# An attention and expert kernel: context sum copied earlier, zeros by transfers, two tiles of tapped queries, keys written by group

**Trace summary.** How to read it: one execution, slowest core, us unless ns; L and a number is a source line. 1 busy time by engine, 2 the same in 40 slices (tenths; PEclk the granted TensorE clock), 3 DMA queues, 4 the chain that set the end, 5 groups by cost and what they waited for, 6 DMA issues and landing times.

```text
span 424.8 us, 7581 instructions
## 1 busy us (share of the span) xinstructions
PE 333.4 (78%) x2127; PEld 270.1 (64%) x2127; DVE 272.8 (64%) x947; ACT 200.2 (47%) x624; POOL 188.2 (44%) x331
## 2 busy tenths in 40 slices
PE   2659788595999999999999999610279897979910
PEld 2448436373777887778778877510269897979910
DVE  0999745844478898989999976658614232323317
ACT  1069356273577775767676777101025442524500
POOL 3026610832133443444444422321377777777730
PEclk9969869887799999999999999655559998989975
DMA  7777003186222121221111120010028874855137
GB/s 215 179 259 245 2 24 106 42 254 191 67 80 83 56 57 57 57 57 56 49 51 52 48 81 0 1 52 2 6 75 254 270 235 155 272 169 171 56 102 219
DMA packets 55107, 46.80 MB, mean 110 GB/s; under 512 B 7663, under 2 KB 44575, under 8 KB 54943
## 3 DMA queue, kind: packets, MB, share of 16 engines
q1 hardware_dynamic: 50126, 39.94, 30.7%
q0 software_dynamic: 2560, 5.25, 4.2%
q10 hardware_dynamic: 2384, 1.18, 1.1%
HBM read 32.07 MB, written 13.11 MB: 106 GB/s over the span
## 4 chain that ended last, share of the span: by engine, by line
PE 55%; DVE 15%; POOL 10%; DMA 8%; issue 6%; SPq 3%; ACT 1%; DVEq 1%; ACTq 0%; POOLq 0%
PE bank L1194 12%; PE bank L1212 11%; POOL x L625 7%; PE bank L1200 6%; DMA ys_d<-eh_all,dest 4%; PE bank L1377 3%; PE bank L1193 3%; POOL ys_d L631 3%; PE bank L1247 3%; PE bank L1181 3%; PE bank L1369 3%; SPq L367 2%; PE bank L1270 2%; DVE pre L848 2%; DVE xn L1007 2%
## 5 line engine op out<-in xcount | busy, mean ns | idle before, releaser
L664 ACT ACTIVATE p<-bank,room 128x128 f32<-128x128 f32 x256 | 73.0, 368 | 28.2 <-DVE room L875 27.1
L767 ACT ACTIVATE room<-bank,b 128x154 f32<-128x154 f32 x128 | 39.3, 390 | 74.4 <-PE bank L1369 74.4
L1194 PE MATMUL bank<-eh_all,pre 128*128 128x512 f32 x128 | 68.9, 621 | 0.0
L1212 PEld LDWEIGHTS bank<-vv,pT 128*128 128x128 f32 x512 | 63.5, 195 | 0.0
L1212 PE MATMUL bank<-vv,pT 128*128 128x9 f32 x512 | 62.3, 249 | 0.0
L1200 PEld LDWEIGHTS bank<-ident,p 128*128 128x128 f32 x256 | 33.1, 145 | 34.5 <-issue 34.0
L658 ACT ACTIVATE pT<-bank 128x512 f32<-128x512 f32 x64 | 38.4, 601 | 35.1 <-PE bank L1200 34.8
L872 DVE TENSOR_REDUCE room<-bank 128x4 f32<-128x512 f32 x64 | 43.9, 686 | 14.3 <-PE bank L1194 12.8
L625 POOL DMA_INDIRECT x<-xn_d,tok x40 | 38.7, 967 | 18.6 <-issue 10.7
L631 POOL DMA_INDIRECT ys_d<-eh_all,dest x40 | 39.3, 982 | 13.2 <-issue 10.1
L546 POOL TENSOR_TENSOR room<-vv,room 128x128 f32<-128x128 f32 x16 | 6.5, 406 | 85.7 <-ACT room L668 85.7
(11 more groups left out here) (216 smaller groups left out, 571.9 us busy)
## 6 DMA issues: line engine op xcount, KB each, us to landing
w1r<-in_w SPq DMA_DIRECT2D x32, 256.0 KB, 3.8
w2r<-in_w SPq DMA_DIRECT2D x32, 256.0 KB, 3.5
kd<-pre SPq DMA_DIRECT2D x12, 256.0 KB, 3.6
eh_all<-kd SPq DMA_DIRECT2D x64, 48.0 KB
qd<-pre SPq DMA_DIRECT2D x16, 192.0 KB, 2.1
pre<-qd SPq DMA_DIRECT2D x64, 48.0 KB
ys_d<-ohcol SPq DMA_DIRECT2D x8, 256.0 KB, 3.0
pre<-ys_d SPq DMA_DIRECT2D x8, 256.0 KB, 5.7
```

The source lines that it names most:

```text
L664: ins = act.activation(p[hg % 2][:, hh, :], bank[2 + hg % 2][:, hh * T:(hh + 1) * T], ACT.Exp, bias=nm[u][:, h:h + 1])
L767: ins = act.activation(he[u % 2][:, c, :], bank[2 * (u % 2) + c // 2][:, (c % 2) * CAP:(c % 2 + 1) * CAP], ACT.Gelu, bias=b1[:, e, c:c + 1])
L1194: pe.matmul(bank[2 + hg % 2][:], qs[u][:, hg, :], kbd[u][:, :, hg, :], start=False, stop=True).then_inc(s["c_conv"], 1)
L1212: ins = pe.matmul(bank[6][:, h * (HD + 1):(h + 1) * (HD + 1)], pT[g % 2][:, hh, :], vv[:, (c - 3) // HG, h, :], start=True, stop=True)
```

**Timings so far.**

- time, median of 3 runs: 426.16 us (425.92 to 426.80)
- profiled execution, its own time: 426.92 us
- its span: 424.8 us
- PE / DVE / ACT / POOL busy: 78% / 64% / 47% / 44%
- 46.98 to 54.58 us: PE, DVE, POOL busy; PE clock: 4.54, 7.60, 5.32 us; 0.72
- 81.8 to 103 us: PE, DVE busy; DMA share: 14.89 of 21.2 us, 9.57; 0.74
- 103 to 117 us: PE busy; PE clock: 13.43 of 14 us; 0.69
- 128 to 139 us: PE busy; PE clock: 11.00 of 11 us; 1.00
- SyncE issues the nine later key writes (L367): from 87.11 us, over 10.23 us
- HBM traffic: 32.07 MB read, 13.11 MB written

**Computes.**

```python
# B=16 batches, T=128 rows, D=128, H=16 heads of 8, E=32 experts, F=512
def xattn(x, hist, ...):                      # x is layer-normalised
    q, k, v = x @ Wq, x @ Wk, x @ Wv          # per head
    attn = q @ k.T * scale
    eh = gelu(ln(hist @ hist_W + hist_b))     # (16, 128, 256)
    aw = softmax(gelu(eh @ ctx_W1 + ctx_b1) @ ctx_W2 + ctx_b2, axis=1)
    cc = sum(eh * aw, axis=1)                 # context sum, one row of 256 per batch
    kp = gelu(ln(cc @ kg_W1 + kg_b1)) @ kg_W2 + kg_b2
    kernels = softmax(kp.reshape(B, H, 9))    # a 3x3 kernel per batch and head
    attn = conv3x3(where(mask, 0, attn), kernels)      # depthwise, padding 1
    p = softmax(where(mask, -inf, attn))
    return (p @ v) @ proj_W + proj_b
x = x + tanh(g_xattn) * xattn(layernorm(x), ctx)
x = x + tanh(g_ffn) * moe(layernorm(x))       # top 2 of 32 experts, gelu, capacity 154
```

**Modification.** The context sum is copied out of its bank after the first 8 of the 16 normalisations of x, and the other 8, their transposes and their row copies move into the chain behind it. The zeros of `qs` and of the key tile (`eh_all`) are written by ten transfers of 256 KB each from a tile of zeros, on SyncE's queue, instead of by GpSimd; SyncE waits for all of them before attention. GpSimd adds the projection's bias to x batch by batch within the attention loop, instead of for all batches ahead of it. There are two tiles `qtap`, used in turn, so the taps of a batch wait for the store of the batch before the last. The keys of batches 4 to 15 are written in three groups, one in each of the first three batches of the loop, instead of all ahead of it.

```diff
-        qtap = flat[:, FREE + 1024:FREE + 1024 + SHIFT3 * T].rearrange("p (k t) -> p k t", k=SHIFT3)
+        qtap = [flat[:, FREE + 1024:FREE + 1024 + SHIFT3 * T].rearrange("p (k t) -> p k t", k=SHIFT3),
+                in_room("causal", [128, SHIFT3, T])]
...
             def put_queries(b):
                 sp.wait_ge(s["c_qt"], 3 * b + 3)
-                sp.dma_start(qd[b].rearrange("k p t -> p k t"), qtap).then_inc(s["st_qd"], 16)
+                sp.dma_start(qd[b].rearrange("k p t -> p k t"), qtap[b % 2]).then_inc(s["st_qd"], 16)
...
-            for j in range(1, B // 4):
-                put_keys(j)
             for b in range(B):
                 if b + 2 < B:
                     put_queries(b + 2)
+                if 1 <= b + 1 < B // 4:
+                    put_keys(b + 1)
+                if b + 2 < B:
                     sp.wait_ge(s["c_conv"], (b + 1) * HG)
                     keys(b + 2, b % 2)
                     queries(b + 2, b % 2)
...
+            sp.wait_ge(s["pads"], 2)
+            sp.wait_ge(s["ehcopy"], B + QUAD)
+            for u in range(2):
+                sp.dma_start(flat[:, FREE + u * 512:FREE + (u + 1) * 512], zeros).then_inc(s["zero_bg"], 16)
             sp.wait_ge(s["pads"], 3)
+            background = eh_all[:].rearrange("p b c -> p (b c)")
+            for u in range(8):
+                sp.dma_start(background[:, u * 512:(u + 1) * 512], zeros).then_inc(s["zero_bg"], 16)
+            sp.wait_ge(s["zero_bg"], 160)
             sp.wait_ge(s["flag"], 1)
...
-        def add_projb(pool):
-            for j in range(0, B, 4):
-                pool.tensor_tensor(x[:, j:j + 4, :], x[:, j:j + 4, :], projb[:].rearrange("p (o d) -> p o d", o=1).broadcast_to([128, 4, D]),
-                                   ALU.add).then_inc(s["x_ready"], 1)
+        def add_projb(pool, n):
+            pool.tensor_tensor(x[:, n, :], x[:, n, :], projb[:], ALU.add).then_inc(s["x_ready"], 1)
...
+                if there(b - 1, B):
+                    add_projb(pool, b - 1)
...
             products(0)
-            add_projb(pool)
             run_causal(pool, step)
...
-            pool.memset(flat[:, FREE:FREE + 1024], 0.0)
             pool.memset(prod[:], 0.0)
             pool.wait_ge(s["seq_pe"], 3)
-            pool.memset(bandw[:, (BAND + 1) * BW:], 0.0)
-            pool.memset(eh_all[:], 0.0).then_inc(s["pads"], 1)
+            pool.memset(bandw[:, (BAND + 1) * BW:], 0.0).then_inc(s["pads"], 1)
...
-            for j in range(4):
-                rows_copy(j)
+            rows_copy(0)
+            rows_copy(1)
             qk_copy(0)
             act.wait_ge(s["seq_dve"], 5)
             act.activation(row16[:, 2:3], row16[:, 3:4], ACT.Sqrt).then_inc(s["seq_act"], 1)
             qk_copy(1)
+            rows_copy(2)
+            rows_copy(3)
             act.wait_ge(s["seq_dve"], 6)
             act.activation(kp[:], kp[:], ACT.Gelu).then_inc(s["seq_act"], 1)
...
             def query_taps(b, r):
                 if r == 0:
-                    wait(dve, s["st_qd"], 16 * b)
+                    wait(dve, s["st_qd"], 16 * (b - 1))
...
                     dve.wait_ge(s["c_proj"], b - 1)
-                    if isinstance(b, int) and b == 2:
-                        dve.wait_ge(s["x_ready"], B // 4)
+                    dve.wait_ge(s["x_ready"], b - 1)
...
             dve.wait_ge(s["x_rstd"], 1)
-            for j in range(4):
-                normalise_x(4 * j, 4 * j + 4)
+            normalise_x(0, 4)
+            normalise_x(4, 8)
 
             dve.wait_ge(s["seq_pe"], 3)
             dve.tensor_copy(cc, bank[5][:, 64:64 + C]).then_inc(s["cc_ready"], 1)
...
             dve.tensor_scalar(flag[:], bank[4][:, 0:1], 0.0, None, ALU.is_equal).then_inc(s["flag"], 1)
+            normalise_x(8, 12)
             dve.wait_ge(s["seq_pe"], 4)
...
             done(dve.tensor_scalar(row16[:, 3:4], kmv[:, 1:2], EPS, None, ALU.add))
+            normalise_x(12, 16)
             dve.wait_ge(s["seq_act"], 4)
...
-            for j in range(4):
+            for j in range(2):
                 x_rows(j)
             pe.wait_ge(s["cc_ready"], 1)
...
-            for n in range(1, 4):
+            project(1)
+            for j in range(2, 4):
+                x_rows(j)
+            for n in range(2, 4):
                 project(n)
```

More of the change, by code:

```diff
@@ L250, in program @@
                  "c_prod c_conv c_nm c_exp c_tr c_pT c_pv c_bsub c_pband c_tail c_o c_osb c_oT c_oTsb c_proj c_x1 c_ln c_aggr c_var c_rstd c_xc c_xcT c_xcsb c_xcopy c_lg c_lgsb c_route c_chosen c_cnt c_csum tok_pool tok_cols "
-                 "pool_pv dve_max dve_rinv x_var x_rstd xn_ready pads qkT_ps qkT_sb v_ps v_sb ld_v1 c_qt st_qd c_shift c_band c_bandps c_foldps "
+                 "zero_bg pool_pv dve_max dve_rinv x_var x_rstd xn_ready pads qkT_ps qkT_sb v_ps v_sb ld_v1 c_qt st_qd c_shift c_band c_bandps c_foldps "
                  "xnT_ps xnT_sb qkv_sb s_kept pv_done o_sb "
@@ L371, in sp_causal @@
                 keys(b, b)
-            for b in range(2):
-                put_queries(b)
-                queries(b, b)
+            put_queries(0)
+            queries(0, 0)
+            put_queries(1)
+            queries(1, 1)
             sp.wait_ge(s["v_sb"], B // 4)
@@ L605, in _ @@
             with pool.Else():
-                add_projb(pool)
+                for n in range(B):
+                    add_projb(pool, n)
                 with pool.Fori(0, B // 2) as i:
@@ L782, in dve_any @@
             dve.wait_ge(s["qkT_sb"], B // 2)
-            dve.wait_ge(s["x_ready"], B // 4)
+            dve.wait_ge(s["x_ready"], B)
             st = Count(dve, s["dve_any"])
@@ L845, in query_taps @@
                     if r == 0:
-                        ins = dve.tensor_scalar(qtap[:, k, :], src, w, None, ALU.mult)
+                        ins = dve.tensor_scalar(qtap[b % 2][:, k, :], src, w, None, ALU.mult)
                     else:
-                        ins = dve.scalar_tensor_tensor(qtap[:, k, :], src, w, qtap[:, k, :], ALU.mult, ALU.add)
+                        ins = dve.scalar_tensor_tensor(qtap[b % 2][:, k, :], src, w, qtap[b % 2][:, k, :], ALU.mult, ALU.add)
                 ins.then_inc(s["c_qt"], 1)
```

**Outcome.** Faster: a run takes 3.9% less time than it did.

The kernel after takes 409.86 us in the median of 4 runs (408.11 to 411.35), against 426.19 us (425.92 to 426.80): a ratio of 0.961, 95% interval 0.957 to 0.966.

The account below looks back on a forecast made before the run. The prediction took attention to be bound by TensorE once it runs, held up before the fourth batch. Gains of 2.5 us up to the scores and 8 us in the loop sum to 10.5 us: 426.16 to 415.7 us, range 410.5 to 420.5 us.

Parts of the forecast that it names:

- The copy starts 4.7 us sooner: Before the first scores: halving the normalisations ahead and clearing by transfers let the context-sum copy start about 4.7 us sooner.
- The inserted work costs 2.2 us in the chain to the taps, so 2.5 us arrive: Copy to first scores: eight normalisations and two row copies inside the chain cost 2.2 us; scores come 2.5 us earlier.
- The zeros might land late: Before the first key writes: 2.5 MB of zeros must land first, so not all of the copy's 4.7 us arrives.
- VectorE's wait of 7.68 us goes because of the second tile: Before 100.61 us VectorE stood still 7.68 us for a query store; a second tap tile makes it await an earlier store.
- The loop gains 8 us: First score to the fourth batch's band products: 38.6 us against 27.5 us at pace, less 3 us allowed, leaves 8 us.
- the pace of 11 us per batch: Attention from the fourth batch on: band products follow every 11 us, so ten steps from the first score need 27.5 us.
- the 3 us allowed for a low clock and for keys behind the spread writes: First attention batches: 3 us deducted for TensorE's low clock after its start and keys queued behind the spread key writes.
- Bias additions stay off the path: Attention loop: adding the projection's bias per batch was claimed to stay off the path; no gain or loss was priced.
- Routing and experts untouched: After attention: routing and experts were claimed to be untouched by the change, with no time gained or lost.
- The feared slower kernel of 428 us: First attention batches: late zeros and key writes starve TensorE about 4 us in three batches, low clock returning; slower: chance 0.03.

**Why the kernel became faster, and why by more than forecast.**

**The main cause** is that in the first batches of attention two things no longer stand ahead of the work that TensorE waits for, each on an engine that takes its work in the order of the program. On SyncE's queue nine key writes stood ahead of the store of the third batch's queries, which left at 97.38 us and now leaves at 80.42 us. On VectorE the slow taps of the second batch stood ahead of the row maxima of the first, without which ScalarE and TensorE could not go on. The three parts of the change in the attention loop (a second tile of tapped queries, the bias by batch, the keys by group) remove both, and carry 12.8 of the 17.3 us gained up to the fourth batch: from the first score to the band products of the fourth batch it took 38.5 us before and 25.7 us after. With just these three undone the stretch took 38.8 us again, and the kernel 422.8 us.

**Keys by group.** The nine key writes held SyncE for 10.23 us ahead of the store of the third batch's queries. With them alone put back the stretch grew by 5.9 us and the time was 415.0 us, although the second tile was kept.

**Second tile or bias by batch.** Before, the taps of the second batch waited for the first store to land, and so ran beside GpSimd's bias additions: six instructions took 6.21 us that take 2.17 us after, and the first batch's row maxima came behind them. Either part alone mends that. Without the second tile the time was 410.2 us, with the bias ahead 409.7 us, both as after; without both the stretch grew by 5.3 us and the kernel took 415.6 us. All three undone cost 13.1 us in the stretch, 1.9 us more than the 5.9 and 5.3 us; which pauses these 1.9 us are was not separated.

**Up to the first score** the gain was 4.5 us. Zeros by transfers are the part that counts on its own: with GpSimd clearing again the first score came 1.2 us later and the fourth batch 2.0 us later. The earlier copy of the context sum alone gave nothing (first score at 74.06 us without it, 74.25 us with it). Both undone cost 2.8 us, in an execution whose normalisations began 0.7 us later than after. The remaining 1.7 us go with TensorE's clock: it was 0.50 (1.2 GHz) from 54.6 to 58.7 us before, and 1.00 (2.4 GHz) after and in all nine kernels with parts undone. That rests on one trace of the kernel before, and what lowered the clock there stays open: the kernel with zeros and copy undone had much the same pause ahead of that stretch (2.56 us against 3.00 us) and kept the full clock.

The steps of the prediction:

- *The copy starts 4.7 us sooner*: right, 55.46 to 50.78 us.
- *The inserted work costs 2.2 us in the chain to the taps, so 2.5 us arrive*: the price was about right, the sum was not. From copy to Gelu the new order took 8.18 us. The old order took 5.86 us at full clock beside GpSimd's clearing and 6.58 us with the zeros by transfers, so the inserted work costs 1.6 to 2.3 us. But before, the same stretch took 7.74 us, at half clock. The net loss was 0.4 us, another 0.3 us were won between the query store and the score, and 4.5 us arrived. The step that failed is this term of the head: it added the inserted work to a stretch that had run at the low clock, as if the low clock would stay.
- *The zeros might land late*: they did hold up the first key write, which could have gone out at 56.4 us, behind the copy of the keys, and went out at 59.77 us (with GpSimd clearing it followed that copy at once). It was still sooner than before (61.91 us), and the query store waited longer for the taps than for the keys, by 0.6 us, so nothing was lost.
- *VectorE's wait of 7.68 us goes because of the second tile*: wrong. With one tile and the keys by group there was no such wait and no loss; with two tiles and the nine key writes ahead of the loop TensorE waited in its stead. The store behind the key writes was late, and the tile only decided who noticed.
- *The loop gains 8 us*: this is the step that failed by most, two terms of its sum being mis-sized; it gained 12.8 us. The first is the pace of 11 us per batch, which made 27.5 us of the ten steps of four heads. TensorE needed 4.7 us from the first score to the second batch's band products, and then 10.4 and 10.6 us for the next two batches, 25.7 us in all; the interval grows to 10.8, 11.0 and 11.1 us only with the batches after, so the pace was read from later batches than those it was used for. The second is the 3 us allowed for a low clock and for keys behind the spread writes, which were not needed: from 80 us on TensorE was busy in 11.00 of 11 us at a clock of 1.00, and the three groups of key writes took 2.44, 1.69 and 1.67 us to issue. The two come to the 4.8 us that were missed.
- *Bias additions stay off the path*: true of the kernel after, wrong of the one before, where together with the single tile they cost 5.3 us.
- *Routing and experts untouched*: right; 17.2 us at the last scores, 17.5 us at the routing. From the first gather to the end took 119.1 us before and 117.9 us after, and that stage took 117.8 to 119.5 us in the traces of the other kernels. The medians differ by 16.3 us and the two profiled executions by 18.8 us; whole times of one kernel scatter enough for that (408.11 to 411.35 us after, the profiled execution being the fastest).

Instead of 2.5 + 8 = 10.5 us the two stages gave 4.5 + 12.8 = 17.3 us. The feared slower kernel of 428 us, in which late zeros and keys behind the spread writes starve TensorE, did not appear.

**What to carry to other kernels.**

On a queue or an engine that works in order, find the transfer or the result that the next stage waits for and count what stands ahead of it. A second buffer does not help while the transfer that fills the next stage is itself issued late. Undo the parts in pairs as well as singly: here two parts each looked worthless, and without both 5 us were lost. And where work is inserted into a stretch that ran at the low clock, price the stretch at both clocks, from rows of the same instructions at either.

**What the runs showed of the hardware.**

GpSimd work next to VectorE stretched it by a factor of two or more in these cases. Sixteen normalisations took 4.18 us with the zeros by transfers and 8.65 us beside the clearing. Beside one clearing instruction alone, which ended at 54.51 us, four normalisations begun at 52.33 us ended at 55.16 us, where four take 1.11 us without it. Six tap instructions took 6.22 us beside four bias additions of 5.13 us in all, and 2.17 us without. The Trainium skill, page "SBUF — State Buffer", section "Who interferes with whom", says that VectorE in a mode that uses both ports, which `tensor_scalar` can enter, shares a port pair with GpSimd and one of the two then blocks fully, and that an instruction with two SBUF inputs contends with GpSimd instructions that read SBUF. The traces agree that both pairs contend: the clearing only writes and slowed `tensor_scalar`, and the additions read and slowed the instructions with two inputs. The rows give only the time of a whole group, so they do not show which single instruction was blocked.

The eight transfers of zeros, 2 MB from SBUF to SBUF, were issued in 5.01 us and moved 318 GB/s over 51.6 to 54.6 us, beside four normalisations, which ran at 0.28 us each.
